# The attention's first 16 maximum units inside the tail slots of FFN1, and an earlier copy of hT and the turned x on ScalarE

### What is the reference?

```python
x = x + gated_linear_attention(layernorm(x))          # not touched
x = x + ffn(layernorm(x))                             # FFN1
x = x + attention(layernorm(x))                       # causal, 16 heads of 16, rope on q and k
x = x + ffn(layernorm(x))                             # FFN2

def ffn(x):                                           # fp4_linear quantises both operands by blocks of 16
    h = silu(fp4_linear(x, w_gate)) * fp4_linear(x, w_up)        # 256 -> 704
    return fp4_linear(h, w_down)                                 # 704 -> 256

def attention(x):
    q, k = rope(x @ Wq.T + bq), rope(x @ Wk.T + bk);  v = x @ Wv.T + bv
    scores = where(causal, -1e30, q @ k.T / sqrt(16))
    return softmax(scores) @ v @ Wo.T + bo
```

### Which lines change?

ScalarE's slot 8 takes the hT copy and the copy of the turned x (`project_turned`) ahead of `project_first_part`. TensorE ends the tail slots 11, 12, 13 and 14 with the units 0 to 5, 6 to 9, 10 to 13 and 14 to 15, in six PSUM banks of FFN1 that are free by then. VectorE takes their maxima at the head of slot 12 (0 to 3), the head and end of slot 13 (4, 5 and 6, 7), and the head and end of slot 14 (8, 9 and 10 to 15). The attention no longer runs them; the tile for the maxima and the attention's semaphores are made before FFN1. `max_end(0)` and `turn_maxima(0)` stay first in the attention.

```diff
--- before.py
+++ after.py
@@ -296,6 +296,10 @@
             last_slot, tail_end = TAIL_SLOT, tiles + ROWS_LAG
         else:
             proj, last_slot, tail_end = None, tiles + 2, tiles + 2
+        if proj:
+            unit_banks = [hT_ps[:, 0:4, :].rearrange("p n t -> p (n t)"), hT_ps[:, 4:8, :].rearrange("p n t -> p (n t)"),
+                          shared_ps[:, :, :].rearrange("p a n -> p (a n)"), proj.misc[:, :], up_ps[:, 0, :],
+                          up_ps[:, 1, :]]
 
         @block.sync
         def _(sp):
@@ -419,9 +423,19 @@
                     if proj and n == 4 and there(t - TURN_LAG):
                         project_normalise(t - TURN_LAG)
 
+            def first_maxima(units):
+
+                for u in units:
+                    ph, i, hh, half = UNITS[u]
+                    dve.wait_ge(attention["done"]["unit"], u + 1)
+                    V.tensor_reduce(attention["maxes"][:, ph, hh, i % HALF_TILES, half:half + 1],
+                                    unit_banks[u % len(unit_banks)][:, 0:unit_keys(i, half)[0]], AX.X,
+                                    ALU.max).then_inc(attention["done"]["unit_max"], 1)
+
             def tail_slot(t, p):
                 if there(t - ROPE_LAG):
                     project_cosines(t - ROPE_LAG)
+                first_maxima(TAIL_MAXIMA.get((t, "head"), ()))
                 if there(t - ROWS_LAG):
                     project_rows_out(t - ROWS_LAG, 0)
                     project_rows_out(t - ROWS_LAG, 1)
@@ -437,6 +451,7 @@
                 if there(t - ROPE_LAG):
                     dve.wait_ge(done["p_cosq"], t - ROPE_LAG + 1)
                     project_rope_sum(t - ROPE_LAG)
+                first_maxima(TAIL_MAXIMA.get((t, "end"), ()))
                 if there(t - PARTS_LAG):
                     project_last_part(t - PARTS_LAG)
 
@@ -577,7 +592,8 @@
                         act.wait_ge(done["h"], t)
                     A(halves(silu[:, 1 - p, :]), gate_ps[:, :, 0:HALF], ACT.Silu).then_inc(done["silu"], 1)
                 project_rows_out(t, 0)
-                if proj and there(t - PARTS_LAG):
+                turned_first = proj and t == tiles
+                if proj and there(t - PARTS_LAG) and not turned_first:
                     project_first_part(t - PARTS_LAG)
                 if in_parts(t - 1):
                     act.wait_ge(done["h_turned_left"], 1)
@@ -598,8 +614,11 @@
                     if t + 2 >= 2:
                         act.wait_ge(done["up"], t + 1)
                     A(xqT[:, p, :, :], xT_ps, ACT.Copy).then_inc(done["xqT"], 1)
+                if turned_first:
+                    project_turned(t - MATMUL_LAG)
+                    project_first_part(t - PARTS_LAG)
                 project_rows_out(t, 1)
-                if proj and there(t - MATMUL_LAG):
+                if proj and there(t - MATMUL_LAG) and not turned_first:
                     project_turned(t - MATMUL_LAG)
                 project_rows_out(t, 2)
                 if proj and there(t - PARTS_LAG):
@@ -755,6 +774,25 @@
                 if proj and there(t - MATMUL_LAG):
                     project_v(t - MATMUL_LAG)
 
+            def first_unit(u):
+
+                ph, i, hh, half = UNITS[u]
+                keys, masked = unit_keys(i, half)
+                if u == 0:
+                    pe.wait_ge(attention["filled"], 2 * 16)
+                    pe.wait_ge(done["p_rows_v"], proj.emptied(HALF_TILES - 1, 2))
+                    pe.wait_ge(done["p_rows_s"], ROW_GROUPS * 2)
+                if u < len(unit_banks):
+                    name = ("hqT", "hqT", "x", "p_xnT", "p_qk_out", "p_v_out")[u]
+                    pe.wait_ge(done[name], tiles)
+                else:
+                    pe.wait_ge(attention["done"]["unit_max"], u - len(unit_banks) + 1)
+                bank, h = unit_banks[u % len(unit_banks)], PHASES[ph][1] * GROUP + hh
+                nc.tensor.matmul(bank[:, 0:keys], attention["QT"][:, 0, h, i * P:(i + 1) * P],
+                                 attention["KT"][:, h, 0:keys], start=True, stop=False)
+                nc.tensor.matmul(bank[:, keys - P:keys], mem["ident_b"][:, :], proj.w["mask_q"][:, :], start=False,
+                                 stop=True).then_inc(attention["done"]["unit"], 1)
+
             def tail_slot(t, p):
                 if there(t - MATMUL_LAG):
                     project_turn_x(t - MATMUL_LAG)
@@ -765,6 +803,8 @@
                 project_turn_rows(t, ROW_GROUPS - 1)
                 if there(t - MATMUL_LAG):
                     project_v(t - MATMUL_LAG)
+                for u in TAIL_UNITS.get(t, ()):
+                    first_unit(u)
 
             enter(pe)
             in_slots(slot, front.READY - 4, last_slot)
@@ -1827,6 +1867,14 @@
 TAIL_SLOT = TILES_B + 1
 
 
+LAST_MATMUL = TILES_B - 1 + MATMUL_LAG
+TAIL_UNITS = {LAST_MATMUL: range(0, 6), LAST_MATMUL + 1: range(6, 10), LAST_MATMUL + 2: range(10, 14),
+              LAST_MATMUL + 3: range(14, 16)}
+TAIL_MAXIMA = {(LAST_MATMUL + 1, "head"): range(0, 4), (LAST_MATMUL + 2, "head"): range(4, 6),
+               (LAST_MATMUL + 2, "end"): range(6, 8), (LAST_MATMUL + 3, "head"): range(8, 10),
+               (LAST_MATMUL + 3, "end"): range(10, 16)}
+
+
 ROWS_BY_VECTOR = (ROW_GROUPS - 1) * (TILES_B - max(0, TAIL_SLOT - ROWS_LAG))
 
 
@@ -2048,7 +2096,7 @@
 
         ident, ident_b = mem["ident"], mem["ident_b"]
         NMAX = GROUP * HALF_TILES
-        maxes = sb("maxes", [P, len(PHASES), GROUP, HALF_TILES, 2])
+        maxes = attention["maxes"]
         minus_max = sb("minus_max", [P, NMAX])
         max_parts = sb("max_parts", [P, 2, NMAX], BF16)
         max_rows = sb("max_rows", [2 * NMAX, P], BF16)
@@ -2135,7 +2183,6 @@
                 VE.tensor_tensor(x[:, c, :], x[:, c, :], out_bank(c), ALU.add).then_inc(done["x_sum"], 1)
 
             enter(dve)
-            max_units(range(UNITS_END[0]))
             max_end(0)
             max_units(range(UNITS_END[0], EARLY_UNITS))
             for m, (ph, s) in enumerate(STEPS):
@@ -2324,8 +2371,6 @@
                 last.then_inc(done["out"], 1)
 
             enter(pe)
-            for u in range(UNITS_END[0]):
-                max_unit(u)
             turn_maxima(0)
             for u in range(UNITS_END[0], EARLY_UNITS):
                 max_unit(u)
@@ -2474,10 +2519,12 @@
                                for n in range(2)]}
             gla_phase(nc, block, gla_done, mem, "gla", BATCH * CHUNKS, w, loads, lent, ffn_w, attention, front1)
         gla_sems.close()
+        att_done = Sems(nc, ctx, "att")
+        attention["done"] = att_done
+        attention["maxes"] = sb("att_maxes", [P, len(PHASES), GROUP, HALF_TILES, 2])
         ffn_phase(nc, block, mem, "ffn1", CHUNKS, ffn_w, front1, gla_over, attention, gla_done)
 
         front2 = Front(nc, ctx, "ffn2", mem, fronts)
-        att_done = Sems(nc, ctx, "att")
 
         def ffn1_over(engine):
```

### What does the profiler show before the change?

The page is one execution under the profiler, slowest core; times in us unless marked ns, Lnnn a source line. Parts: engine busy times, 40 slices in busy tenths (PEclk is TensorE's granted clock), DMA queues, the critical chain, the costliest instruction groups (busy, mean ns, idle before and its releaser), DMA issues.

```text
span 572.0 us, 8992 instructions; the slowest of 8 cores (566.5 to 572.0 us)
## 1 busy us (share of the span) xinstructions
PE 483.6 (85%) x2994; PEld 316.7 (55%) x2994; DVE 424.1 (74%) x991; ACT 257.8 (45%) x592; POOL 262.9 (46%) x397
## 2 busy tenths in 40 slices
PE   4677698878887888997898789999999987878996
PEld 3566587776874455565465535444444324545664
DVE  2789989888685789877248687897678721798964
ACT  4534645574443111226757335557476783212121
POOL 3688989888634457756653003000000120475541
PEclk9777888798876989999999589999999998999998
DMA  8920000000003000000000000000000000000000
GB/s 224 260 46 2 0 2 1 2 1 1 1 2 74 1 0 2 0 1 0 1 0 2 2 2 2 2 2 0 2 2 2 2 1 1 0 11 9 18 10 28
DMA packets 8126, 10.27 MB, mean 18 GB/s; under 512 B 969, under 2 KB 7634, under 8 KB 8018
## 3 DMA queue, kind: packets, MB, share of 16 engines
q1 hardware_dynamic: 8082, 9.71, 6.3%
HBM read 8.60 MB, written 1.05 MB: 17 GB/s over the span
## 4 chain that ended last, share of the span: by engine, by line
PE 54%; DVE 25%; issue 9%; POOL 7%; ACT 5%; DMA 0%; DVEq 0%; POOLq 0%; ACTq 0%
PE att_OT_ps L2286 6%; DVE att_maxes L2098 5%; PE att_ST L2269 5%; PE att_MX L2236 5%; PE ffn_shared_ps L751 5%; PE ffn_up_ps L634 3%; PE ffn_gate_ps L634 3%; PE gla_score_ps L1641 2%; PE ffn_gate_ps L652 2%; PE gla_z_ps L1699 2%; DVE front_xn L218 2%; PE ffn_hT_ps L718 2%; DVE ffn_hq L166 2%; DVE ffn_hscale L87 2%; DVE ffn_h L114 1%
## 5 line engine op out<-in xcount | busy, mean ns | idle before, releaser
L2098 DVE TENSOR_REDUCE att_maxes<-att_MX 128x1 f32<-128x512 f32 (+3 forms) x192 | 93.8, 550 | 20.3 <-PE att_MX L2239 13.8
L2214 ACT ACTIVATE att_PT<-att_ST 128x512 f32<-128x512 f32 (+3 forms) x192 | 83.2, 492 | 38.3 <-PE att_ST L2272 27.1
L206 POOL TENSOR_SCALAR front_rstd<-front_mv 128x1 f32<-128x1 f32 x16 | 8.2, 512 | 149.0 <-DVE front_mv L200 148.9
L2236 PE MATMUL att_MX<-att_KT,att_QT 128*128 128x512 bf16 (+3 forms) x192 | 61.8, 344 | 5.4 <-DVE att_maxes L2098 3.5
L2269 PE MATMUL att_ST<-att_QT,att_KT 128*128 128x512 bf16 (+3 forms) x192 | 60.6, 328 | 2.8 <-ACT att_PT L2214 2.3
L751 PE MATMUL ffn_shared_ps<-wdT,ffn_hqT 128*128 128x256 f32 x192 | 52.1, 416 | 1.4 <-ACT ffn_hqT L594 0.9
L751 PEld LDWEIGHTS ffn_shared_ps<-wdT,ffn_hqT 128*128 128x128 f32 x192 | 36.5, 202 | 16.7 <-issue 7.4
L634 PE MATMUL ffn_gate_ps<-wgT,ffn_xqT 128*128 128x352 f32 x128 | 44.2, 490 | 1.1 <-ACT ffn_xqT L600 1.1
L1641 PE MATMUL gla_score_ps<-gla_qq,gla_kk 128*128 128x64 f32 x160 | 28.8, 304 | 18.4 <-POOL gla_ks L1302 9.0
L634 PE MATMUL ffn_up_ps<-wuT,ffn_xqT 128*128 128x352 f32 x128 | 44.3, 470 | 0.0
L578 ACT ACTIVATE ffn_silu<-ffn_gate_ps 128x704 f32<-128x704 f32 x16 | 12.1, 757 | 69.8 <-PE ffn_gate_ps L634 62.4
(11 more groups left out here) (252 smaller groups left out, 1229.6 us busy)
## 6 DMA issues: line engine op xcount, KB each, us to landing
att_KT<-const_fills SPq DMA_DIRECT2D x1, 1024.0 KB, 11.3
att_QT<-const_fills SPq DMA_DIRECT2D x1, 1024.0 KB, 7.1
out<-x_all SPq DMA_DIRECT2D x8, 128.0 KB, 1.7
x_all<-x SPq DMA_DIRECT2D x1, 768.0 KB, 12.1
att_QT<-L_ffn_w_down SPq DMA_DIRECT2D x1, 704.0 KB, 12.7
att_QT<-L_ffn_w_gate SPq DMA_DIRECT2D x1, 640.0 KB, 6.2
att_QT<-L_ffn_w_up SPq DMA_DIRECT2D x1, 640.0 KB, 7.4
gla_mask<-const_level_masks SPq DMA_DIRECT2D x1, 448.0 KB, 11.8
```

The lines of the kernel that those rows point to most:

```text
L2098: VE.tensor_reduce(maxes[:, ph, hh, i % HALF_TILES, half:half + 1], MX[:, u % UNIT_RING, 0:unit_keys(i, half)[0]], AX.X, ALU.max).then_inc ...
L2214: A(PT[:, m % 2, hh, cs:QHALF], ST[:, (GROUP * m + hh) % SCORE_RING, cs:QHALF], ACT.Exp, scale=SCALE_B).then_inc(done["exp"], 1)
L2236: last = mm(MX[:, u % UNIT_RING, 0:keys], QT[:, PHASES[ph][0], h, at:at + P], KT[:, h, k_first:k_first + keys], start=True, stop=not masked)
```

### What were the times without the change?

| | |
|---|---|
| time, 3 runs | 572.9 us (572.32 to 580.8) |
| profiled execution, its time | 573.81 us |
| its span, slowest core | 572.0 us (cores 566.5 to 572.0) |
| granted clock, by core | 0.919 to 0.937 |
| TensorE busy | 483.6 us, 85% of the span |
| VectorE busy | 424.1 us, 74% |
| ScalarE busy | 257.8 us, 45% |
| GpSimd busy | 262.9 us, 46% |
| chain that ended last | TensorE 54%, VectorE 25%, issue 9%, GpSimd 7%, ScalarE 5% |
| maxima of the attention in the chain | 5% of the span (L2098) |

### Faster or slower?

Run time went down by 1.5%.

| | before | after |
|---|---|---|
| median, all runs | 576.85 us (572.32 to 585.2, 4 runs) | 566.02 us (564.29 to 576.88, 4 runs) |
| ratio | 1 | 0.985, 95% interval 0.9802 to 0.9899 |
| profiled execution, its time | 573.81 us | 564.29 us |
| its span, slowest core | 572.0 us | 562.5 us |
| spans of the 8 cores | 566.5 to 572.0 us | 560.7 to 562.5 us |

The ratio leaves disturbed runs out, which the medians do not; on the 572.9 us before it is 8.6 us less (5.8 to 11.3).

A forecast was written before the change was run, and what follows sets the result against it. Bounds in turn: TensorE waiting for the turned x, TensorE and VectorE waiting for each other in the tail, VectorE alone at the attention's start. 2.0 + 4.9 - 1.7 = 5.2 us off 572.9: 567.7 us, between 564.8 and 571.3.

The forecast's parts named there:

- the cost in the tail: FFN1's tail: twelve unit matmuls ahead of a row turn cost 1.4 us, maxima in small gaps 0.3 us; 1.7 us lost.
- The earlier copies: Last full slot, slot 8: ScalarE's reordered copies let TensorE's QK projection start up to 2.2 us sooner; 2.0 us counted.
- The last six maxima: Attention's start: ten maxima hidden in the tail, six behind the last row copy taking 3.9 us; end 4.9 us sooner.
- All of it on the path: Whole kernel: the net 5.2 us shortens the time in full, since the attention behind the maxima is only moved.
- The other side, 575 us: Tail and attention's start: clock stays low as TensorE idles, units delay row turns by 6.9 us of maxima; time 575 us.

### Why was the prediction right in its direction and too small in its size?

The forecast was 567.7 us, 5.2 us less; measured were 566.02 us and a ratio of 0.985, 8.6 us less with an interval of 5.8 to 11.3 us. The main cause is as forecast: the first phase's maxima, which stood alone on the path at the attention's start, are now in FFN1's tail, ten of the 16 in waits of VectorE and the last six right behind its last row copy. From its last row copy to the end of these maxima it took 9.11 us before and takes 4.14 us now. What was missed is TensorE's clock, which the change holds at its higher level in the tail and which had made parts of the old path slow: most of the difference to the forecast is one term, the cost in the tail, which was forecast at 1.7 us and was a gain of 0.84 us.

- **The earlier copies, forecast at 2.0 us of the 2.2 us that TensorE would wait less at most.** Held, a little too small: TensorE's wait for the turned x in slot 8, the last with FFN work, went from 2.5 us or more to 0.31 us or less. The forecast read the projection behind this wait to start at 284.46 us; it began at 283.93 us, and 284.46 is the second of its four matmuls, but no term hung on it. With ScalarE's order changed alone the stretch from VectorE's seventh to its eighth addition of the down projection, in which slot 8 lies, went from 15.79 us on six cores to 13.42 us on all, and the time by a ratio of 0.9938 (0.9912 to 0.9964). On the other two the old stretch was 17.38 us, because TensorE's clock fell behind the wait of 2.68 us: the down projection's twelve matmuls took 3.98 us there, and 3.05 us now. The profiled kernel's slowest core was one of the two, so there the step was worth 3.96 us. The forecast, read from this core, had no term for this low clock. It was not all lost time: in slot 7 the same core had been 0.61 us faster than the others (12.20 against 12.81 us between the sixth and the seventh addition).
- **The last six maxima, forecast to end 4.9 us sooner.** Held. They take 3.40 us, not the 3.9 us of the estimate. From the last row copy to the end of the maxima the slowest core took 9.52 us before, and gained 5.38 us; a typical core took 9.11 us and gained 4.97 us. The Trainium skill, VectorE: DVE Perf Modes, section "The TRN2 errata — SBUF-src ops pay a fixed extra latency per instruction", gives a VectorE operation from PSUM to SBUF 120 cycles and one per element at 0.96 GHz, by which one of 512 columns is an estimated 658 ns; the trace agrees, with 0.68 us for such a maximum.
- **The cost in the tail, forecast at 1.7 us.** This step failed, in sign. The forecast had twelve matmuls of the moved units delay a row turn by 1.4 us, and the maxima in the tail's gaps cost 0.3 us. The tail, from VectorE's eighth addition to its last row copy, got 0.84 us shorter instead (29.24 to 28.40 us), and 0.32 us on the slowest core. Slot 12 did become longer, by 0.64 us and not by 1.4, as the twelve matmuls ahead of its row turn took 0.78 us: they ran at the higher clock, while the forecast had taken 0.18 us each from a stretch with a clock of 0.71. Slots 13 and 14 then became 0.70 and 0.79 us shorter. In the old tail the granted clock was 0.73 over 11 us on the slowest core and 0.58 on core 0, where 32 row turns took 3.88 us in a row; in the new one it is 1.00 over such a stretch on cores 0 and 5 alike, and they take 2.7 us with the wait between them (in slot 13 from 312.29 to 315.02). That this is the clock and not VectorE's new order was shown by adding only the units' matmuls to the kernel before, with no maximum moved: the tail went to 28.30 us, 0.94 us shorter with 32 matmuls more. With the maxima in it as well it is 28.40 us, so they cost 0.10 us.
- **"All of it on the path."** Held for nearly all of it. Behind the first maxima the rest took 238.8 us before and 239.2 us now (medians of eight cores, which lie 237.5 to 239.2 and 238.0 to 239.3 us); from the seventh addition up to there the way is 8.2 us shorter on a typical core and 9.7 us on the slowest, whose whole span fell by 9.5 us. What makes up the 0.4 us was not tried.
- **The other side, 575 us: the clock stays low because TensorE idles behind the last six, and the units delay the tail by all their maxima.** The idle came, 3.8 us of it, and the clock was 0.61 from 324 to 328 us on the slowest core. In the 5 us behind the end of the maxima it is 0.50 to 0.66 now, and was 0.66 to 0.76 before, so it is a little lower. No cost of it shows: the two cores with 0.50 have the shortest rest, 238.0 us. The units delayed the tail by nothing in sum.

The sum by measurement is 2.37 + 0.84 + 4.97 = 8.18 us on a typical core; 2.54 of the 2.98 us beyond the forecast are the term of the tail. The parts overlap in the tail alone: the copies by themselves gave 3.06 us and the units by themselves 5.81 us (ratio 0.9894, 0.9845 to 0.9942), because either of them shortens the tail by 0.7 to 0.8 us and both do so only once. With the last six units left at the attention's start, 2.53 us of the gain are lost between the same markers, and the measured ratio is 0.9907 (0.9879 to 0.9936).

The clock has two levels here, 2.4 and 1.2 GHz. Two matmuls of 128 columns follow each other by 0.05 to 0.06 us in the new tail (307.00, 307.06, 307.11), where the granted clock is 1.00, and by 0.11 us at the attention's start (324.31, 324.42, 324.53), where it is 0.61. The Trainium skill, TensorE: Matmul & The Clock Gate, section "Wait — 56ns, not 53.3ns?", has 55.6 ns at 2.4 GHz and 106.7 ns at 1.2 GHz for this width, and the trace agrees with both. The same page, section "What's actually happening", says that the gate goes by how busy the engine has lately been; the run with added matmuls agrees.

### What carries over to other kernels?

Before costing matmuls that you put into a tail with gaps, look at the granted clock of that stretch: at a low clock they can give back more than they take, because what already runs there becomes faster (here 32 more matmuls made the tail 0.94 us shorter, though the time of the whole kernel, at a ratio of 0.9994, 0.9966 to 1.0023, could not show it). Price moved work at the clock of the place where it will run, not of the place it comes from. A reduction that stands alone at the start of a stage is worth moving into the other engine's waits at the end of the stage before, even where its last part only follows a copy without a gap (2.53 us of the gain here).

### What did the runs show of the hardware that was not expected?

The same program at the same place keeps or loses the clock by core. With the old order of ScalarE, TensorE waits 2.5 to 2.7 us in slot 8, and in the three kernels that have it (before, units alone, added matmuls alone) the clock fell there on 5 of 24 cores, at 1.59 us each; with the new order the wait is at most 0.31 us, and it fell on none of 24.

Which cores these were can be told one slot earlier. Four of the five had gone through slot 7 at a granted clock of 1.00, in 12.2 us between VectorE's sixth and seventh addition. The 19 others with the old order had already lost some of it there (0.85 to 0.89 in either half of the slot), in 12.8 us; the fifth, with 12.98 us, fell in both slots. So a core that fell in slot 8 was about 1.0 us behind the others at its end, not 1.59 us. Four cores with the new order had also kept 1.00 through slot 7, and all of them took the 13.42 us of the rest in slot 8, so it is the order of the copies that spares them the fall. What makes a core keep the clock in slot 7 was not tried.

The waits ahead of a fall can be short. In the old tail on core 0 the longest wait of TensorE was 1.97 us, and right behind it 32 row turns took 3.88 us.
